# Leaving out unused score and transposition columns, five parameter loads, and a split store of the last output tile, in a one-core audio tower kernel

## What was changed

- The distances are put in another order: the bank of seven holds 48, 128, 64, 192, 96, 256 and 32, and the two banks of sixteen hold 31 to 16 and 15 to 0. Columns below the smallest distance of a bank (of a step, in the bank of seven) are no longer computed: 16 in the first bank of sixteen (VectorE's products, the score matmuls, ScalarE's copy), 32 in the first step of the bank of seven. Its second step started at column 128 before, and does so after.
- Transpositions of the third tile turn 118 rows instead of 128, and those of the bank of seven 104 rows instead of 128; the copy of the third band tile takes 4 x 118 columns instead of 512. The pads are zeroed once at the start.
- The parameters come in five loads: biases with the first pair of convolution weights, the other two pairs (behind the load of the first sequence), what the attention needs, the set-up tables, and the rest. Two semaphores (`gates_in`, `late_in`) stand for the new loads.
- One of the five matmuls on zeros is gone.
- The output's first 256 rows are stored once two tiles are done, and the last 118 rows as 112 and 6.

```diff
--- before.py
+++ after.py
@@ -16,8 +16,8 @@
 DENSE = LOCAL + 1
 FAR = [48, 64, 96, 128, 192, 256]
 NFAR = len(FAR)
-FAR_ORDER = [128, 48, 192, 64, 256, 96]
-OFFS = [LOCAL - j for j in range(DENSE)] + FAR_ORDER
+APART = [48, 128, 64, 192, 96, 256, LOCAL]
+OFFS = APART + [LOCAL - 1 - j for j in range(LOCAL)]
 NO = len(OFFS)
...
 LAST = NO - CH * CW
 LSTEPS = -(-LAST // CG)
+COLS = [LAST + c * CW for c in range(CH)] + [0]
 KPAD = max(FAR)
...
 FIELDS = [
-    ("conv", 6 * D), ("bias", 12), ("ident", 128),
+    ("bias", 12), ("conv", 6 * D), ("ident", 128),
     ("qkv", 3 * D), ("gatew", D),
...
 ALLCOLS = _at
-SHORT = min(FAR_ORDER[0::2])
+DENSE_AT = APART.index(LOCAL)
+SKIP = [min(OFFS[COLS[c]:COLS[c] + CW]) for c in range(CH)]
+APART_SKIP = [min(APART[r::LSTEPS]) for r in range(LSTEPS)]
+APART_ROWS = 32 * (CG - 1) + HEADS
 BZ, BF, BO, BQ, BK, BV, BG, BOUT, B1 = 0, 1, 2, 3, 4, 5, 6, 7, 8
...
 
         conv_in, par_in, scratch_zero = sem("conv_in"), sem("par_in"), sem("scratch_zero")
+        late_in, gates_in = sem("late_in"), sem("gates_in")
         pads_zero, zeros_ready, hbias_ready = sem("pads_zero"), sem("zeros_ready"), sem("hbias_ready")
         tables_ready, setup_step, casts_ready = sem("tables_ready"), sem("setup_step"), sem("casts_ready")
...
                 if q_:
                     for read in READ[name]:
-                        eng.wait_ge(read, q_.b + 1)
+                        eng.wait_ge(read, (2 if name == "dn" else 1) * (q_.b + 1))
                     return
 
@@ -252,8 +257,8 @@
 
         @block.sync
         def _(sp):
-            cut = COL["ident"][0]
-            sp.dma_start(par[:, 0:cut], params[:, 0:cut]).then_inc(conv_in, 16)
+            early, cut = COL["conv"][0] + 2 * D, COL["ident"][0]
+            sp.dma_start(par[:, 0:early], params[:, 0:early]).then_inc(conv_in, 16)
 
             def load_x(q_):
 
@@ -311,17 +316,22 @@
                 sp.dma_start(vfar[q_.s][:, :, :], back).then_inc(vfar_in[q_.s], 16)
 
             def store_out(q_):
-                sp.wait_ge(out_ready, q_.b + 1)
-                full = 128 * (TT - 1)
+                full, even = 128 * (TT - 1), N // 16 * 16
+                sp.wait_ge(out_ready, 2 * q_.b + 1)
                 sp.dma_start(out[q_.b, 0:full, :].rearrange("(t p) d -> p t d", p=128),
                              osb[q_.s][:, 0:TT - 1, :]).then_inc(out_stored[q_.s], 16)
-                sp.dma_start(out[q_.b, full:N, :], osb[q_.s][0:N - full, TT - 1, :]).then_inc(out_stored[q_.s], 16)
+                sp.wait_ge(out_ready, 2 * q_.b + 2)
+                sp.dma_start(out[q_.b, full:even, :], osb[q_.s][0:even - full, TT - 1, :]).then_inc(out_stored[q_.s], 16)
+                sp.dma_start(out[q_.b, even:N, :], osb[q_.s][even - full:N - full, TT - 1, :]).then_inc(out_stored[q_.s], 16)
 
             load_x(Seq(0, 0, 0))
+            sp.dma_start(par[:, early:cut], params[:, early:cut]).then_inc(gates_in, 16)
             load_x(Seq(1, 1, 0))
-            sp.dma_start(par[:, cut:PCOLS], params[:, cut:PCOLS]).then_inc(par_in, 16)
+            late = COL["outw"][0]
+            sp.dma_start(par[:, cut:late], params[:, cut:late]).then_inc(par_in, 16)
             sp.dma_start(prod[1][:, :, :].rearrange("p c n -> p (c n)")[:, 0:ALLCOLS - PCOLS],
                          params[:, PCOLS:ALLCOLS]).then_inc(par_in, 16)
+            sp.dma_start(par[:, late:PCOLS], params[:, late:PCOLS]).then_inc(late_in, 16)
             load_x(Seq(2, 0, 1))
 
             sp.wait_ge(pads_zero, 1)
@@ -378,8 +388,8 @@
             store_out(seq[13])
             store_out(seq[14])
             store_out(seq[15])
-            sp.wait_ge(out_stored[0], 32 * BATCH // 2)
-            sp.wait_ge(out_stored[1], 32 * BATCH // 2)
+            sp.wait_ge(out_stored[0], 48 * BATCH // 2)
+            sp.wait_ge(out_stored[1], 48 * BATCH // 2)
 
 
         @block.tensor
@@ -388,13 +398,15 @@
             ident = P("ident")
 
             pe.wait_ge(zeros_ready, 1)
-            for _ in range(5):
+            for _ in range(4):
                 mm(home("q")[:, 0:KPAD], k[0][:, 0:128], k[0][:, 0:KPAD], start=True, stop=True)
             pe.wait_ge(conv_in, 16)
 
             def convolve(q_, g, *before, head=False):
                 if head:
                     pe.wait_ge(x_in[q_.s], 16 * (q_.g + 1))
+                if is_first(q_) and g:
+                    pe.wait_ge(gates_in, 16)
                 freed(pe, before)
                 dst = home("zfo"[g])[:, 0:N]
                 mm(dst, P("conv", 2 * g * D, (2 * g + 1) * D), xT[q_.s][:, 0:N], start=True, stop=False)
@@ -415,7 +427,8 @@
                 freed(pe, before)
                 pe.wait_ge(xrow_ready, q_.b + 1)
                 for t in range(TT):
-                    done = tr(home("xb")[:, t * 128:(t + 1) * 128], xrow[:, t, :], ident)
+                    n = min(128, N - t * 128)
+                    done = tr(home("xb")[:, t * 128:t * 128 + n], xrow[0:n, t, :], ident[0:n, 0:n])
                 done.then_inc(x_turned, 1)
 
             def project(q_, what, *before, head=False):
@@ -442,12 +455,12 @@
                 freed(pe, before)
                 pe.wait_ge(p_ready[c][r], q_.b + 1)
                 src, n, end = (prod[c], CW // CG, CW) if c < CH else (fprod, LSTEPS, LAST)
-                lo = SHORT if c == CH and not first else 0
+                lo = SKIP[c] if c < CH else APART_SKIP[r]
                 for g in range(CG):
                     j = n * g + r
                     if j < end:
                         only = c == CH and g == CG - 1
-                        done = mm(home(f"s{c}")[32 * g:32 * g + 32, lo:N], ew[:, c * CW + j, :], src[:, j, lo:N],
+                        done = mm(home(f"s{c}")[32 * g:32 * g + 32, lo:N], ew[:, COLS[c] + j, :], src[:, j, lo:N],
                                   start=first or only, stop=last or only)
                 done.then_inc(p_used[c][r], 1)
 
@@ -455,15 +468,17 @@
                 freed(pe, before)
                 pe.wait_ge(scT_ready[c], q_.b + 1)
                 for t in range(TT):
-                    done = tr(home(f"ts{c}")[:, t * 128:(t + 1) * 128], scT[:, c, t * 128:(t + 1) * 128], ident)
+                    n = 128 if c < CH else APART_ROWS
+                    done = tr(home(f"ts{c}")[:, t * 128:t * 128 + n], scT[0:n, c, t * 128:(t + 1) * 128], ident[0:n, 0:n])
                 done.then_inc(ts_mm[c], 1)
 
             def turn_band(q_, t, *before, head=False):
                 freed(pe, before)
                 if head:
                     pe.wait_ge(band_in[q_.s], 16 * (q_.g + 1))
+                n = min(128, N - t * 128)
                 for i in range(PAIRS):
-                    done = tr(home(f"tb{t}")[:, i * 128:(i + 1) * 128], band[:, t, i * 128:(i + 1) * 128], ident)
+                    done = tr(home(f"tb{t}")[:, i * 128:i * 128 + n], band[0:n, t, i * 128:(i + 1) * 128], ident[0:n, 0:n])
                 done.then_inc(bandT_mm[t], 1)
 
             def attend(q_, t, *before, head=False):
@@ -483,10 +498,14 @@
                 freed(pe, before)
                 pe.wait_ge(onorm_ready, q_.b + 1)
                 for t in range(TT):
-                    done = tr(home("ot")[:, t * 128:(t + 1) * 128], onorm[:, t, :], ident)
+                    n = min(128, N - t * 128)
+                    done = tr(home("ot")[:, t * 128:t * 128 + n], onorm[0:n, t, :], ident[0:n, 0:n])
                 done.then_inc(o_turned, 1)
 
             def out_project(q_, *before):
+                if is_first(q_):
+                    pe.wait_ge(late_in, 16)
+                    pe.wait_ge(casts_ready, 1)
                 freed(pe, before)
                 pe.wait_ge(ao_ready, q_.b + 1)
                 for t in range(TT):
@@ -497,7 +516,8 @@
                 freed(pe, before)
                 pe.wait_ge(xrow2_ready, q_.b + 1)
                 for t in range(TT):
-                    done = tr(home("x2b")[:, t * 128:(t + 1) * 128], xrow2[:, t, :], ident)
+                    n = min(128, N - t * 128)
+                    done = tr(home("x2b")[:, t * 128:t * 128 + n], xrow2[0:n, t, :], ident[0:n, 0:n])
                 done.then_inc(x2_turned, 1)
 
             def logits(q_, *before, head=False):
@@ -866,7 +886,8 @@
             def score_copy(q_, c):
                 act.wait_ge(p_used[c][SCORE_LAST[c]], q_.b + 1)
                 after(act, ts_mm[c], q_.b)
-                A(scT[:, c, 0:N], home(f"s{c}")[:, 0:N], ACT.Copy).then_inc(scT_ready[c], 1)
+                lo = SKIP[c] if c < CH else APART_SKIP[0]
+                A(scT[:, c, lo:N], home(f"s{c}")[:, lo:N], ACT.Copy).then_inc(scT_ready[c], 1)
 
             def value_rows(q_):
 
@@ -879,7 +900,12 @@
             def band_copy(q_, t):
                 act.wait_ge(bandT_mm[t], q_.b + 1)
                 after(act, pv_mm[t], q_.b)
-                A(bandT[t][:, :], home(f"tb{t}")[:, 0:BW], ACT.Copy).then_inc(bandT_ready[t], 1)
+                if t < TT - 1:
```

(46 more changed lines are left out.)

## The program it belongs to

```python
OFFSETS = [0, 1, ..., 32, 48, 64, 96, 128, 192, 256, 384, 512, 768, 1024]   # the last four lie beyond 374 rows
def attn(x):                                    # x is the layer-normalised h, 16 x 374 x 128, 8 heads of 16
    q, k, v = split(x @ W_qkv + b_qkv)
    j = pos[None, :] - OFFSETS[:, None]         # valid where j >= 0
    km = k[:, :, max(j, 0)] * (1 + scale_embed)
    scores = einsum('bhnd,bhond->bhon', q, km) / sqrt(16) + eff_pb
    scores = where(valid, scores, -inf)
    out = einsum('bhon,bhond->bhnd', softmax(scores, over o), v[:, :, max(j, 0)]) * if_gain
    return out * sigmoid(x @ W_gate + b_gate) @ W_out + b_out
h = conv_scan(x)
h = h + attn(layernorm(h))
h = h + moe(layernorm(h))                       # router over 64 experts, top 2, capacity 128, shared FFN of 512
```

## The kernel as it stood

| | |
|---|---|
| median of 3 runs | 434.08 us (433.19 to 434.54) |
| profiled execution, its own time | 433.5 us |
| profiled execution, span | 431.7 us |
| PE busy | 409.7 us (95%), 4554 instructions |
| DVE busy | 385.6 us (89%), 873 instructions |
| POOL busy | 373.1 us (86%), 389 instructions |
| ACT busy | 323.7 us (75%), 728 instructions |
| chain that ended last | PE 77%, DVE 12%, issue 4%, ACT 3%, POOL 2% |
| DMA | 56.08 MB, mean 130 GB/s |

### Profiler output for the unedited kernel

How to read it: one execution, slowest core, us unless ns; L and a number is a source line. 1 busy time by engine, 2 the same in 40 slices (tenths; PEclk the granted TensorE clock), 3 DMA queues, 4 the chain that set the end, 5 groups by cost and what they waited for, 6 DMA issues and landing times.

```text
span 431.7 us, 12681 instructions
## 1 busy us (share of the span) xinstructions
PE 409.7 (95%) x4554; PEld 279.5 (65%) x4554; DVE 385.6 (89%) x873; ACT 323.7 (75%) x728; POOL 373.1 (86%) x389
## 2 busy tenths in 40 slices
PE   8788899999999999999999999999999999998884
PEld 5444364767767676776767677675767676766763
DVE  2497999899999999999999999999999999999563
ACT  3856769778686877878687886868788796858773
POOL 6696999999989989898998989898998999997611
PEclk9999999999999999999999999999999999999998
DMA  7530776443817264471726447272734547265500
GB/s 234 185 104 6 194 182 186 105 149 82 215 55 197 64 155 142 108 195 49 198 73 144 142 121 183 56 199 77 178 96 119 165 102 195 50 191 124 138 14 24
DMA packets 78702, 56.08 MB, mean 130 GB/s; under 512 B 28304, under 2 KB 71344, under 8 KB 78512
## 3 DMA queue, kind: packets, MB, share of 16 engines
q1 hardware_dynamic: 78640, 55.28, 47.8%
HBM read 35.56 MB, written 19.70 MB: 128 GB/s over the span
## 4 chain that ended last, share of the span: by engine, by line
PE 77%; DVE 12%; issue 4%; ACT 3%; POOL 2%; DVEq 0%; POOLq 0%; ACTq 0%
PE bank L450 19%; PE bank L539 9%; PE bank L516 8%; PE bank L426 6%; PE bank L400 6%; PE bank L401 5%; DVE prod L1228 5%; PE bank L478 5%; PE bank L466 4%; PE bank L458 3%; PE bank L508 2%; POOL prod L1698 2%; PE bank L493 2%; PE bank L418 2%; PE bank L434 2%
## 5 line engine op out<-in xcount | busy, mean ns | idle before, releaser
L1698 POOL TENSOR_TENSOR prod<-q,k 128x1496 f32<-128x1496 f32 x48 | 144.6, 3030 | 18.7 <-ACT k L852 16.0
L1228 DVE SCALAR_TENSOR_TENSOR prod<-bank,par,k 128x1496 f32<-128x1496 f32 x80 | 140.9, 1767 | 0.0
L450 PE MATMUL bank<-prod,ew 128*32 128x374 f32 x1024 | 87.5, 479 | 2.4 <-DVE prod L1228 1.2
L1683 POOL TENSOR_TENSOR fprod<-q,k 128x374 f32<-128x374 f32 (+6 forms) x112 | 80.2, 749 | 0.0
L450 PEld LDWEIGHTS bank<-prod,ew 128*32 128x32 f32 x1024 | 31.2, 109 | 47.8 <-issue 40.1
L953 ACT ACTIVATE hid<-bank,par 128x374 f32<-128x374 f32 x64 | 36.3, 576 | 23.7 <-PE bank L516 21.9
L786 ACT ACT_TABLE_LOAD x40 | 51.3, 1283 | 1.4 <-PEq L1918 0.7
L516 PE MATMUL bank<-x,par 128*128 128x374 f32 x128 | 48.3, 483 | 1.9 <-ACT x L906 1.9
L539 PE MATMUL bank<-par,hid 128*128 128x128 f32 x384 | 47.9, 276 | 0.0
L539 PEld LDWEIGHTS bank<-par,hid 128*128 128x128 f32 x384 | 45.9, 192 | 2.5
L400 PE MATMUL bank<-xT,par 128*128 128x374 f32 x96 | 40.5, 503 | 1.2 <-ACT vtok L877 0.6
(11 more groups left out here) (119 smaller groups left out, 875.4 us busy)
## 6 DMA issues: line engine op xcount, KB each, us to landing
band<-band_scratch SPq DMA_DIRECT2D x16, 768.0 KB, 5.1
band_scratch<-attn SPq DMA_DIRECT2D x64, 180.4 KB, 3.0
vnear<-v_scratch SPq DMA_DIRECT2D x48, 192.0 KB, 3.0
v<-v_scratch SPq DMA_DIRECT2D x32, 192.0 KB, 4.2
v_scratch<-vtok SPq DMA_DIRECT2D x16, 192.0 KB, 3.0
xT<-x_dram SPq DMA_DIRECT2D x16, 187.5 KB, 3.4
vfar<-v_scratch SPq DMA_DIRECT2D x16, 128.0 KB, 3.4
out_dram<-osb SPq DMA_DIRECT2D x16, 128.0 KB
```

What stands on the lines that cost most here:

```text
L450: done = mm(home(f"s{c}")[32 * g:32 * g + 32, lo:N], ew[:, c * CW + j, :], src[:, j, lo:N], start=first or only, stop=last or only)
L1228: v.scalar_tensor_tensor(bass.AP(prod[c][:, :, :].tensor, part * N, [[CW * N, 128], [PARTS * N, w], [1, N]]), home("q")[:, 0:N].unsqueeze( ...
L1683: last = g.tensor_tensor(fprod[:, i, o:N], q[q_.s][:, o:N], k[q_.s][:, KPAD:KPAD + N - o], ALU.mult)
L1698: g.tensor_tensor(bass.AP(prod[c][:, :, :].tensor, part * N, [[CW * N, 128], [PARTS * N, w], [1, N]]), q[q_.s][:, :].unsqueeze(1).broadcas ...
```

## Measured

Run time stayed within half a per cent, down by 0.36%.

| | before | changed |
|---|---|---|
| median | 434.12 us (11 runs) | 432.57 us (11 runs, 431.53 to 433.39) |
| ratio | | 0.9964, interval 0.9955 to 0.9974 |
| profiled execution, its own time, span | 433.5 us, 431.7 us | 433.39 us, 431.6 us |
| PE, DVE busy | 409.7, 385.6 us | 409.5, 382.7 us |
| POOL busy | 373.1 us | 380.9 us |

The change makes the kernel faster by 0.36%, 1.55 us. Forecast was 4.7 us, and the measured time lies above the range. The busy times already point at one engine: VectorE has less work, as wanted, but GpSimd is busy for 7.8 us more, though it too lost columns.

What follows compares the result with a forecast made beforehand. TensorE was taken to bound the kernel through the middle, VectorE to pace the ramp. Savings of 2.3 (score matmuls), 0.3 (transpositions), 0.4 (ramp), 0.8 (start) and 0.9 (end) summed to 4.7 us, giving 429.4 us, range 428.0 to 431.4.

Steps and rivals of the forecast that it cites:

- No longer aligned as before: Way to a slower kernel: products wait more, with delayed loads at the start and a third store: 435.5 us; slower 0.02.
- Score matmuls: TensorE in the middle: 96 columns less a turn save 0.16 us, 2.3 us over about 14 turns.
- Transpositions: TensorE in the middle: 10 or 24 columns less save at most 0.07 us a turn, counted as 0.3 us in all.
- VectorE in the ramp: Ramp: four of five products lose 16 columns, 0.075 us each; about six on the chain save 0.4 us.
- Start: Start: fifth warm-up matmul goes and a smaller first parameter load lets the convolution follow directly, saving 0.8 us.
- End: Last store: 112 rows spread over all DMA engines, the 1.1 us trickle goes, a third issue costs 0.33: 0.9 us less.

## Looking back

### Why the prediction was wrong: GpSimd's products, whose work the diff seemed to leave as it was

**The main cause.** The change sorts the distances anew, and so the rows of k that GpSimd multiplies begin one column later: 14, 13 and 12 columns before k's own first column instead of 15, 14 and 13 (the new and the old beginnings below). In this kernel a GpSimd product of 128 x 1496 float32 takes 2.85 us when its rows of k begin at remainder 1 or 2 modulo four columns (16 bytes) from the start of the tile, and 3.4 us at remainder 3 or 0. The change made it two slow ones of three instead of one. The changed kernel took 0.9964 of the time of the kernel before (432.6 us). With that undone alone, by handing GpSimd the three parts with the old beginnings, it took 0.9903 (429.4 us); with k moved three columns up in its tile and nothing else it took 0.9883 (429.5 us). The kernel before, given the new beginnings alone, went from 433.5 to 436.3 us, a ratio of 1.0067, 2.9 us. The forecast of 429.4 us was a ratio of 0.989: the missing 3 us are GpSimd's, and the rest of the change comes to what was forecast.

**Why 0.5 us a turn cost only 3 us of sixteen turns.** GpSimd paces the kernel at both ends only. The turning of h by TensorE marks each sequence: the ramp is the time from the second to the fifth, the middle from the fifth to the last, the drain from there to VectorE's last output instructions. Windows of the kernel before (from:to, length, busy us of PE, PEld, DVE, ACT, POOL, clock, DMA share, GB/s):

```profile
45.00:70.00 25.00, 23.46 (x278) 13.43 (x279) 24.74 (x44) 17.78 (x36) 24.84 (x22) 1.00 0.74 192
200.00:226.00 26.00, 26.00 (x297) 18.52 (x295) 24.96 (x59) 20.13 (x47) 23.53 (x25) 1.00 0.50 131
345.00:370.00 25.00, 24.25 (x302) 17.06 (x295) 24.50 (x57) 19.59 (x47) 24.69 (x25) 1.00 0.49 128
```

In the middle GpSimd has over 2 us to spare in 26 and TensorE none: the slow product is absorbed, and in the changed kernel GpSimd is busy for 24.20 of those 26 us. In the ramp and in the last turns GpSimd is busy for all but 0.2 to 0.3 of 25 us, and every microsecond that it loses is paid. With the new beginnings alone the kernel before lost 1.68 us in the ramp and 1.13 in the drain, and in eleven middle turns it was 0.09 us faster.

All eight profiled executions sort by GpSimd's busy time: the kernel before and the three changed kernels with a start of k that favours GpSimd (the old beginnings, k three columns up, k one column up) have it busy for 369.9 to 373.1 us and take 64.84 to 65.02 us in the ramp and 66.84 to 67.32 in the drain. The changed kernel, the same with the old start, the same with the single last store, and the kernel before with the new beginnings have 380.9 to 381.6 us, and 66.16 to 66.70 and 68.45 to 68.77.

**The step that failed.** The prediction summed TensorE in the middle, VectorE in the ramp, and both ends. It took GpSimd's products as unchanged, since their shape was, so they had no term in the sum, and took VectorE for the pacing engine in the ramp. The runs showed 0.53 us more of GpSimd in each turn and some 3 us in the whole, and GpSimd as the engine that sets the pace there; the two are close in the window above (24.84 against 24.74 us of 25), and it took the kernel before with slower GpSimd products to tell them apart. "No longer aligned as before" stood only in its account of how the kernel could become slower, without a look at which product was already the slow one: three instructions of one shape at 3.43, 2.85 and 2.86 us in one turn were in the trace before.

**Score matmuls: right.** 96 columns at 1.69 ns were to save 0.16 us of TensorE a turn; the block of score matmuls fell from 6.20 to 6.05 us.

**Transpositions: too small.** Their shortening was to bring nearly nothing, since the load of 128 columns of weights stays and was thought to set the pace: 102 ns for a matmul record of 64 columns against 109 for a transposition of 128. The load did stay, 141 ns in both kernels, but the matmul record fell with the columns:

```profile
L472 PE MATMUL bank<-par,scT 128*128 128x128 f32 x96 | 13.4, 274 | 0.0
L472 PE MATMUL bank<-par,scT 104*128 104x104 f32 x48 | 7.0, 252 | 0.0
L472 PEld LDWEIGHTS bank<-par,scT 104*128 104x128 f32 x48 | 5.4, 141 | 0.4 <-issue 0.2
```

24 columns less are 22 ns less. Of the 0.24 us by which a middle turn shortened, the score matmuls gave 0.15; 0.09 us are left for the transpositions, where 0.02 were counted, and 0.06 of them are seen in the nine transpositions of the scores (0.98 to 0.92 us). The 102 ns came from ordinary float32 matmuls, which leave two records each and whose weight load took 191 ns; they are another kind of instruction. Both terms together were put at 2.6 us over 14 turns, 2.0 over eleven; the eleven turns of the middle gave 2.67.

**VectorE in the ramp: gave little.** 0.4 us were forecast, on the view that VectorE paces the ramp. Its products did get shorter (1767 to 1701 ns), but with GpSimd's old beginnings restored the ramp of the changed kernel is 64.90 us against 65.02 in the kernel before, and with the new beginnings it is 66.16 to 66.51 against 66.70: 0.1 to 0.5 us.

**Start: probably too large.** 0.8 us were forecast from one warm-up matmul less and a smaller first load. The first convolution began 0.6 us earlier (4.67 instead of 5.27 us), but it met TensorE before it ran at full pace, and the first turning of h was only 0.29 us earlier. The first two convolution records of the kernel before, the first four of the changed one, and the first four of the changed one with the old beginnings for GpSimd (the same start):

```profile
5.27 0.79 PE L400 MATMUL bank<-xT,par 128*128 128x374 f32 x2
```

```profile
4.67 1.09 PE L412 MATMUL bank<-xT,par 128*128 128x374 f32 x2
5.60 0.79 PE L413 MATMUL bank<-xT,par 128*128 128x374 f32 x2
```

```profile
4.67 1.45 PE L412 MATMUL bank<-xT,par 128*128 128x374 f32 x2
5.92 1.38 PE L413 MATMUL bank<-xT,par 128*128 128x374 f32 x2
```

The weight loads tell the same. In the last of these executions one at 5.30 us took 0.34 us, with 0.29 us of idle time before it, where 0.19 us is usual, and in the changed kernel a load in the stretch with a granted clock of 0.50 took as long, after the same idle time:

```profile
5.30 0.34 PEld L413 LDWEIGHTS bank<-xT,par 128*128 128x128 f32 x1 [0.29 <-issue]
```

```profile
20.00 0.34 PEld L439 LDWEIGHTS bank<-xn,par 128*128 128x128 f32 x1 [0.29 <-issue]
```

So TensorE begins at its lower level in every one of these executions, though the column of the granted clock shows 1.00 there. The last weight load of 0.34 us begins anywhere from 3.82 to 6.59 us, and the first turning of h comes later with it: 11.68 to 12.47 us in the three executions with the old start, 11.66 to 12.57 in the five with the new one. One trace can't price the start. With three loads and five warm-up matmuls put back, the ratio rose from 0.9964 to 0.9977, 0.6 us, with overlapping intervals.

**End: right.** 0.9 us were forecast for storing the last 118 rows as 112 and 6. With the single store put back the stretch behind the last output instructions was 4.34 us instead of 3.37, 1.0 us, and the ratio rose by 0.0027, 1.2 us; the DMA engines trickled at 38 GB/s with a share of 0.14 for a microsecond. Another 0.3 us (4.59 to 4.34) came from the earlier store of the first 256 rows, for which the forecast had no term. The Trainium skill (DMA: Bandwidth & Descriptors, "Why a DMA increments its semaphore by 16 and not by 1") says that a transfer of this kind uses the largest number of engines up to 16 that divides the outer dimension of both its sides: that gives 2 for 118, 16 for 112 and 6 for 6. The trace agrees: 0.12 to 0.14 of 16 engines is two of them.

**The half clock.** In the profiled execution of the changed kernel TensorE ran at 1.2 GHz from 19 to 22 us, after 1.84 us of idling, and the first turns took 1.5 us longer. It is no property of the change as a whole: four further executions with the same four warm-up matmuls kept 2.4 GHz there and had a stretch of 13.9 us, as the kernel before, which idled just as long. A second stretch at 1.2 GHz, of some 3 us between 44 and 50 us, appears in five of the eight profiled executions: in this one, in that of the kernel before with GpSimd's new beginnings, and in the three changed kernels whose medians were 429.4 to 429.5 us. The ramps named above don't depend on it: 64.84 to 64.90 us with it and 65.02 without, 66.16 and 66.70 with it and 66.50 and 66.51 without. Neither stretch explains the median: the executions of the changed kernel with a mean clock of 0.999 or more took 432.2 to 432.8 us.

**How far the agreement of the rest is luck.** Without GpSimd's loss the change comes out at the forecast 0.989, but not term by term. The transpositions and the earlier first store gave more than was counted, VectorE and, as far as the traces show, the start gave less, and these misses about cancel.

### What to carry to other kernels

When a diff changes an offset, look up every instruction that reads with it, also those whose shape stays: instructions of one shape with two durations in one turn are the sign that the start of a row counts. Price a slower engine by the stretches in which it has no idle time, which are often the ramp and the drain and not the middle. For a store at the end choose row counts that spread over all DMA engines; the last transfer is waited for in full.

### What the runs showed of the hardware

GpSimd's float32 products in SBUF depend on where the rows of the second operand begin, with q's rows at the start of their tile or a multiple of 16 columns into it:

| remainder of k's first column, modulo 4 | product 128 x 1496 | product 128 x 342 |
|---|---|---|
| 0 | 3.4 us | 0.926 us |
| 1 | 2.84 us | 0.801 us |
| 2 | 2.85 us | not run |
| 3 | 3.4 us | 0.924 us |

The row at which the product is written began at remainder 0 or 2, and both durations occur with either (with k at remainder 3, 3.43 and 3.39 us; at remainder 2, 2.83 and 2.86). VectorE's products don't show the effect: the four of 128 x 1432 in one turn of the changed kernel begin in k at the four remainders and take 1.70, 1.70, 1.71 and 1.70 us. They are another instruction, though, whose q lies in PSUM. That the duration goes by the remainder within 16 bytes fits what the Trainium skill (SBUF — State Buffer, "Specifications (TRN2)") states, that SBUF has lines of 16 bytes and that each cross to a new one costs. The count of lines alone does not order the cases: a row of 374 columns lies in 94 lines from remainder 0, 1 or 2 and in 95 from 3, and remainder 0 was measured as slow as 3. Whether the remainder of k or the distance between the remainders of q and k decides was not tried, since q always began at remainder 0; the mechanism stays open.
